# Layer 2 of a four-layer graph network: the rounds' start in one stage, softmax's division after the sum

## The chip, the cores and the metric

The kernel runs on one core of one Trainium2 chip. The metric is the device time of one execution, in microseconds (us); lower is better. One program holds all four layers.

## The reference, cut to what matters

3,125 nodes with 128 features, 100,000 edges sorted by destination. Layer 2 is a graph attention with three rounds; the other layers are not touched.

```python
def _gat_layer(h, d, src, dst, W0_l, W1_l, W2_l, Wa_l, N):
    t = d @ W0_l
    z = h @ W1_l
    z_i = h @ W2_l
    e = leaky_relu(concatenate([z[src], z[dst], t], axis=1) @ Wa_l)[:, 0]
    m = segment_max(e, dst, num_segments=N)
    ex = exp(e - m[dst])
    denom = segment_sum(ex, dst, num_segments=N)
    alpha = ex / denom[dst]
    z_neighbor = segment_sum(z[src] * alpha[:, None], dst, num_segments=N)
    return relu(z_i + z_neighbor)

h = attr
for l in range(3):
    h = _gat_layer(h, d, src, dst, W0[l], W1[l], W2[l], Wa[l], N)
x = _layernorm(x + h)
```

## The kernel before

Nodes lie in SBUF as 25 tiles of 128 rows by 128 features (NT = 25; seven PSUM banks of four tiles, NBANK = 7). Edges lie as 128 rows of 784 values (J = 784), so one vector operation over all edges is 128x784, and a segment that runs over a row's end needs a carry from row to row. `z` holds the layer's running features, `y` the messages' table, `kept` (DRAM) the layer's input.

Everything is written as a chain of blocks. A block gives each engine its own instruction stream, and all engines meet at its end. `dve_steps` is a block of VectorE operations, each of which waits for the one before (`link`); `load` is a block of DMAs that SyncE issues, and by default waits for.

One round of `layer_of_attention` goes:

- `turn` (L240): 25 transposes of `z` through PSUM into `t1`, drained by VectorE and ScalarE in turns.
- `linear_t` (L264): `t2` is W1 applied to `t1`, seven matmuls of 512 columns.
- `project_round` (L1625 on): 25 matmuls of `t2` with the attention vectors (two columns each, L1642), then 25 with W1 into `y` and 25 with W2 into `z` (L1649). VectorE splits the source values into three bf16 parts (`split`, L794 to L798) and copies `y` out, ScalarE copies `z` out.
- `row_logits`: streams the edge lists from DRAM and builds the logits. SyncE's first DMA of it (`lo_b<-lo_d`, L1698) marks its start in the trace.
- `segment_softmax`, `_softmax_b`: segment maxima by scans and `_carries`, exp on ScalarE (L1888), then sums by two scans (L1852, L1854), a second `_carries`, two corrections, a reciprocal (L1914) and a multiplication, all 128x784; the shares go to DRAM (`al_d`, L203).
- `pair_pass`: the weighted sum over edges, by 20 groups (NGI) of 120 items, each in three chunks. GpSimd first gathers the shares' rows (L1442, 20 indirect DMAs); TensorE turns them (L1383); VectorE splits them and multiplies them onto one-hot masks (`me`, L1341) that SyncE streams from DRAM two chunks ahead (`hi_hot`, `lo_hot`); TensorE builds (L1399), ScalarE copies out (L1367), TensorE spreads (L1415); from the third group on ScalarE takes a finished group out (`take`, L1358) and GpSimd scatters it to `agg` in DRAM (L1448, two per group). `take(g)` waits for the scatter of group g-3.
- `load` of `agg` (1,600 KB, L203), then `z + agg` (L2152) and relu (L2153) over all nodes.

Ahead of the rounds: `z` is a copy of `x`, `x` is stored to `kept` (waited for), and the 18 pieces of the layer's weights are loaded (waited for). Behind them: `kept` is loaded, added, and `layer_norm` follows (first instruction L364).

## Time and profile before

| what | value |
|---|---|
| runs | 5406.11, 5416.52, 5424.2 us; median 5416.52 |
| profiled execution | 5414.84 us, of which its span is 5413.1 us |
| TensorE (matmul) busy | 3396.1 us, 63% of the span |
| VectorE busy | 3604.1 us, 67% |
| ScalarE busy | 1226.9 us, 23% |
| GpSimd busy | 2066.2 us, 38% |
| granted TensorE clock, mean | 0.768 of 2.4 GHz |
| DMA | 1040.10 MB, 192 GB/s over the span |

The span runs from the first instruction to the last. Layer 2 lies between 1910 and 4105 us. The profile's own chain of work covers only the last layer norm, because blocks meet at barriers; so the stretches between blocks are read from the timeline, and stages from tables of stretches. A busy share over the whole span is a mean over stages with different limits.

### The profile page before, as it was taken

What the parts mean: (1) busy time and instruction counts of PE and PEld (TensorE: products, weight loads), DVE (VectorE), ACT (ScalarE), POOL (GpSimd) and SP (SyncE); (2) the same over time, 40 slices, a digit from 0 to 9 for tenths busy, and PEclk for the clock granted to TensorE, in tenths of its full rate; (3) what the DMA queues carried; (4) which work ended last, traced back from release to release, by engine and by line L of the source; (5) the groups of instructions that cost most, each with busy time, mean ns of one, the idle gap of its engine ahead of it and who ended that gap; (6) DMA issues with size and microseconds to landing.
All of it is one profiled execution on the core that took longest, in us unless ns stands there. A gap on an engine that the chain in (4) does not pass through costs nothing. (4 is left out here: it accounts for less than half of the span.)

```text
span 5413.1 us, 121565 instructions
## 1 busy us (share of the span) xinstructions
PE 3396.1 (63%) x45122; PEld 2837.2 (52%) x45123; DVE 3604.1 (67%) x7791; ACT 1226.9 (23%) x1757; POOL 2066.2 (38%) x2007
## 2 busy tenths in 40 slices
PE   1554444325599556699775997749992666109991
PEld 0343333323599532699524997319981555108881
DVE  3579998763655459655397553876542999548885
ACT  0111111102366200466202663006650000000000
POOL 0677777760211020111101111211112777777772
PEclk9765555558799878799897998879995555559995
DMA  3468888860577248677395774857762777444441
GB/s 65 107 169 253 257 260 273 264 200 3 204 281 283 84 137 214 220 277 287 111 263 176 282 280 146 228 165 284 280 220 59 224 221 221 149 123 129 122 119 48
DMA packets 466847, 1040.10 MB, mean 192 GB/s; under 512 B 77241, under 2 KB 252559, under 8 KB 435544
## 3 DMA queue, kind: packets, MB, share of 16 engines
q1 hardware_dynamic: 384632, 882.78, 50.0%
q0 software_dynamic: 63968, 119.13, 8.7%
q10 hardware_dynamic: 17856, 32.51, 1.6%
q8 instruction: 303, 4.96, 0.4%
q14 instruction: 88, 0.72, 0.0%
HBM read 815.09 MB, written 223.99 MB: 192 GB/s over the span
## 5 line engine op out<-in xcount | busy, mean ns | idle before, releaser
L724 POOL DMA_INDIRECT rows<-table,idx_now x1568 | 1577.1, 1006 | 521.6 <-issue 455.9
L1341 DVE TENSOR_TENSOR me<-hi_hot,e 128x2000 bf16<-128x2000 bf16 x720 | 820.7, 1196 | 631.9 <-DMA hi_hot<-m_d 503.9
L1367 ACT COPY mix<-ps 128x500 f32<-128x500 f32 x960 | 952.4, 1152 | 771.0 <-PE ps L1399 768.6
L1399 PEld LDWEIGHTS ps<-me,lo_hot 128*128 128x128 bf16 x28800 | 779.8, 96 | 83.4 <-DVE me L1341 44.7
L1399 PE MATMUL ps<-me,lo_hot 128*128 128x50 bf16 x28800 | 786.7, 186 | 53.4 <-DVE me L1341 40.8
L1415 PE MATMUL ps<-mix,y 128*128 128x240 f32 x3000 | 645.9, 369 | 2.0 <-ACT mix L1367 1.1
L1415 PEld LDWEIGHTS ps<-mix,y 128*128 128x128 f32 x3000 | 556.1, 190 | 36.4 <-ACT mix L1367 1.7
L1448 POOL DMA_INDIRECT agg<-by_item,to_node x120 | 157.4, 1312 | 1036.9 <-ACT by_item L1358 1000.9
L1054 DVE TENSOR_SCALAR lo_hot<-iota_l,lo_s 128x128 bf16<-128x128 bf16 x2400 | 410.6, 285 | 0.0
L1200 PE MATMUL ps<-ident,rows 128*128 128x128 f32 x784 | 201.7, 408 | 326.1 <-DMA rows<-table,idx_now 325.8
L1740 DVE SCALAR_TENSOR_TENSOR prod<-hi_b,hi_p,ps 96x784 bf16<-96x784 bf16 x384 | 391.6, 1020 | 8.1 <-DMA hi_b<-hi_d 5.6
L1561 PE MATMUL ps<-u,lo_hot 128*128 128x100 bf16 x2352 | 252.7, 273 | 213.2 <-DVE hi_mask L1584 212.5
L1208 PE MATMUL ps<-ident,scan 128*128 128x128 f32 x784 | 202.3, 410 | 251.9 <-DVE scan L1143 251.8
L1143 DVE TENSOR_TENSOR_SCAN scan<-mask,scan,ps 128x512 f32<-128x512 bf16 x196 | 249.6, 1273 | 158.6 <-PE ps L1200 156.7
L1200 PEld LDWEIGHTS ps<-ident,rows 128*128 128x128 f32 x784 | 141.2, 211 | 369.7 <-DMA rows<-table,idx_now 225.8
L748 ACT COPY idx_now<-idx_a 128x4 int32 (+1 forms) x392 | 75.8, 195 | 1069.0 <-DMA rows<-table,idx_now 982.3
L1183 ACT COPY back<-ps 128x512 f32<-128x512 f32 x196 | 114.9, 586 | 887.6 <-PE ps L1208 887.6
L1755 PE MATMUL ps<-prod,row_sel 96*128 96x392 bf16 x768 | 225.8, 381 | 126.6 <-DVE prod L1740 124.9
L1208 PEld LDWEIGHTS ps<-ident,scan 128*128 128x128 f32 x784 | 149.1, 215 | 284.4 <-DVE scan L1143 262.7
L1442 POOL DMA_INDIRECT share_rows<-al_d,tile_i x60 | 65.8, 1097 | 593.0 <-POOLq L180 549.2
L1561 PEld LDWEIGHTS ps<-u,lo_hot 128*128 128x128 bf16 x2352 | 171.7, 120 | 222.6 <-issue 222.6
L910 DVE TENSOR_SCALAR ind<-iota_w,rel_a 128x256 f32<-128x256 f32 x784 | 245.8, 375 | 58.2 <-PE ps L812 50.6
(383 smaller groups left out, 4695.0 us busy)
## 6 DMA issues: line engine op xcount, KB each, us to landing
lo_hot<-l_d SPq DMA_DIRECT2D x240, 1280.0 KB
hi_hot<-m_d SPq DMA_DIRECT2D x240, 500.0 KB, 6.4
l_d<-lo_hot SPq DMA_DIRECT2D x120, 640.0 KB, 4.0
lo_b<-lo_d SPq DMA_DIRECT2D x192, 392.0 KB, 6.4
hi_b<-hi_d SPq DMA_DIRECT2D x192, 294.0 KB, 5.3
scan_d<-back SPq DMA_DIRECT2D x196, 256.0 KB, 3.6
ahead<-rows ACTq DMA_DIRECT2D x124, 256.0 KB
early<-ahead SPq DMA_DIRECT2D x124, 256.0 KB, 2.7
```

The source lines that it names most:

```text
L724: nc.gpsimd.indirect_dma_start(out=self.rows[:, t, :], out_offset=None, in_=table, in_offset=bass.IndirectOffsetOnAxis(ap=self.idx_now[:, ...
L910: last = nc.vector.tensor_scalar(ind, self.iota_w[:], self.rel_a[:, col], None, ALU.is_equal)
L1054: v.tensor_scalar(self.lo_hot[:, g - 1, n], self.iota_l[:], self.lo_s[:, here], None, ALU.is_equal)
L1143: v.tensor_tensor_scan(out=scan[:, g % 2, :], data0=self.mask[:, g, :], data1=ps[:, (g % 2) * BANK:(g % 2 + 1) * BANK], initial=scan[:, (g ...
L1200: last = nc.tensor.transpose(ps[:, at:at + P], self.rows[:, g * G + k, :], self.ident[:])
L1208: last = nc.tensor.transpose(ps[:, at:at + P], scan[:, g % 2, k * P:(k + 1) * P], self.ident[:])
L1341: last = v.tensor_tensor(me[:, s, n], hi_hot[:, s], self.e3[:, n, ch * CI:(ch + 1) * CI].rearrange("p (n t) -> p n t", t=2).unsqueeze(2).t ...
L1367: nc.scalar.copy(mix[:, g % 2, :, :, b * BI:(b + 1) * BI].rearrange("p h r i -> p i h r"), ps[:, at:at + BI * HIREL].rearrange("p (i h r) ...
L1399: last = nc.tensor.matmul(ps[:, at:at + HIREL], lo_hot[:, s, item, :], me[:, s, part, item // 2, :, item % 2], start=part == 0, stop=part ...
L1415: last = nc.tensor.matmul(ps[:, y_at(a):y_at(a) + REL * GI], rows[:, h, :], mix[:, a, h].rearrange("p r i -> p (r i)"), start=h == 0, stop ...
L1561: nc.tensor.matmul(ps[:, at:at + ku * NT], self.lo_hot[:, h, c], u3[:, n].rearrange("p k i -> p (k i)"), start=n == 0, stop=n == 2)
L1740: v.scalar_tensor_tensor(out=prod[:, p % 2], in0=hi_b[:, s, p % 2, :].rearrange("p (h c) -> p h c", h=2), scalar=self.hi_p[0:PH, 0:1], in1 ...
```

## The change

1. **The start of a round** is one block, `round_start`. SyncE reads `agg` in seven pieces of up to four tiles, each with its own semaphore. VectorE adds each tile, scaled by the reciprocal of its node's sum, to `z`; TensorE turns a bank of four tiles; ScalarE applies relu on the way out of PSUM (a plain copy in round 0, which has no `agg`); TensorE multiplies each tile once with a 258-column matrix: W1, W2, and W1 applied to the two attention vectors. Six PSUM banks take products; VectorE copies even tiles out, ScalarE odd ones, three copies each. VectorE comes to its even tiles behind all of its additions. The split of the source values comes last.
2. **The 258-column matrices** are made once, ahead of the rounds, in a small block (three transposes, a copy, three matmuls, a copy). The store to `kept` and the weights' load are no longer waited for where they are issued.
3. **Softmax** stores exp itself and returns; the sums' scans, carries, corrections, reciprocal and multiplication over edges are gone from there.
4. **In `pair_pass`** (with `sums`), SyncE loads exp, VectorE scans it once (128x784), carries it over rows with the help of two TensorE matmuls, and corrects it; SyncE stores the totals ahead of the third chunk's masks; GpSimd, behind its 20 gathers, gathers the total of each node's last edge with 25 indirect DMAs. The scratch is the second half of `mix`, so ScalarE waits for the store before group 1. 
5. **The end** loads `agg`, then `kept` behind it, adds by tiles with the scale, and does relu and the last addition in one operation.

```diff
-    def project_round(self, x_t, h_t, w, att, w_own):
+    def round_start(self, w, later):
+        product = lambda i: (2 + i % PRODS) * BANK
...
+                if later:
+                    @block.sync
+                    def _(sp):
                         for b in range(NBANK):
+                            i = slice(4 * b, 4 * b + len(tiles(b)))
+                            sp.dma_start(agg[:, i, :], self.agg.rearrange("(i p) f -> p i f", p=P)[:, i, :]).then_inc(self.agg_in[b].sem, 16)
 
                 @block.vector
                 def _(dve):
+                    if later:
+                        link(v.reciprocal(self.den_n[:], self.den_n[:]))
+                        for b in range(NBANK):
+                            dve.wait_ge(self.agg_in[b].sem, agg0[b] + 16)
+                            for i in tiles(b):
+                                last = v.scalar_tensor_tensor(out=z[:, i, :], in0=agg[:, i, :], scalar=self.den_n[:, i:i + 1],
+                                                              in1=z[:, i, :], op0=ALU.mult, op1=ALU.add)
+                            last.then_inc(self.z_added.sem, 1)
+                    for i in range(0, NT, 2):
+                        at = product(i)
+                        dve.wait_ge(self.tile_made.sem, product0 + i + 1)
+                        v.tensor_copy(y[:, i, :], ps[:, at:at + D])
+                        v.tensor_copy(z[:, i, :], ps[:, at + D:at + 2 * D])
+                        v.tensor_copy(uv[:, i, :], ps[:, at + 2 * D:at + 2 * D + 2]).then_inc(self.even_out.sem, 1)
...
                     v.tensor_copy(self.v1[:], uv[:, :, 1]).then_inc(self.v_made.sem, 1)
+                    self.split(link, uv[:, :, 0], [self.u96[:, n, 0:NT] for n in range(PARTS)], rest[:])
+
+                @block.tensor
+                def _(pe):
+                    for b in range(NBANK + 1):
...
+                            for n, i in enumerate(tiles(b)):
+                                at = b % 2 * BANK + n * P
+                                last = nc.tensor.transpose(ps[:, at:at + P], z[:, i, :], self.ident[:])
+                            last.then_inc(self.z_turned.sem, 1)
...
+                        pe.wait_ge(self.t_made.sem, made0 + b)
+                        for i in tiles(b - 1):
+                            before = i - PRODS
+                            if before >= 0:
+                                out, out0 = (self.odd_out, odd0) if before % 2 else (self.even_out, even0)
+                                pe.wait_ge(out.sem, out0 + before // 2 + 1)
+                            nc.tensor.matmul(ps[:, product(i):product(i) + 2 * D + 2], t1[:, i * P:(i + 1) * P], w, start=True, stop=True).then_inc(
+                                self.tile_made.sem, 1)
...
@@ _pair_pass @@
             def _(sp):
+                if sums is not None:
+                    sp.wait_ge(self.loaded.sem, stored_shares)
+                    sp.dma_start(ex, sums).then_inc(self.sum_in.sem, 16)
                 for ch in range(NCH):
                     s = ch % 2
+                    if ch == 2 and sums is not None:
+                        sp.wait_ge(self.sum_made.sem, sum_made0 + 1)
+                        sp.dma_start(total_d, total).then_inc(self.sum_kept.sem, 16)
...
+                def segment_totals():
+                    self.link(dve, v.memset(self.den_n[:], 1.0))
+                    self.link(dve, v.memset(self.carry_row[0:1, 0, :], 0.0))
+                    dve.wait_ge(self.sum_in.sem, sum_in0 + 16)
+                    v.tensor_tensor_scan(out=total, data0=self.b["go_f"][:], data1=ex, initial=0.0,
+                                         op0=ALU.mult, op1=ALU.add).then_inc(self.sum_scanned.sem, 1)
...
+                if sums is not None:
+                    pool.wait_ge(self.sum_kept.sem, sum_kept0 + 16)
+                    for i in range(NT):
+                        nc.gpsimd.indirect_dma_start(
+                            out=self.den_n[:, i:i + 1], out_offset=None, in_=self.sums_d, bounds_check=EP - 1, oob_is_err=False,
+                            in_offset=bass.IndirectOffsetOnAxis(ap=self.last_n[:, i:i + 1], axis=0)).then_inc(self.sum_back.sem, 16)
...
@@ _softmax_b @@
+        if lg_d is None:
+            self.load([(by_b(al_d, n), l[:, n, :]) for n in range(k)], wait=False)
+            return
+
...
@@ layer_of_attention @@
-            with self.scope():
-                t1, t2 = self.nodes("t1", "t2")
-                self.turn(t1, z)
-                self.linear_t(t2, [(w1[:, r, :], t1)])
-
-                self.project_round(t1, t2, w1[:, r, :], att[:, r, :], w2[:, r, :])
+            self.round_start(w[:, r, :], r > 0)
...
-            self.pair_pass(shares[0], y)
-            with self.scope():
-                agg = self.sb("agg", [P, NT, D])
-                self.load([(agg[:], self.agg.rearrange("(i p) f -> p i f", p=P))])
-
-                @self.dve_steps
-                def _(link):
-                    link(v.tensor_tensor(view(z), view(z), agg[:], ALU.add))
-                    link(v.tensor_scalar(z[:], z[:], 0.0, None, ALU.max))
-
+            self.pair_pass(shares[0], y, sums=True)
```

## Rows read from the trace of the kernel before

**Rows 1.** Table of stretches: us, busy us of each engine (instructions), clock, DMA share, GB/s
```profile
2866.00:2904.00 38.00, 4.04 (x16) 2.58 (x16) 26.12 (x27) 0.86 (x1) 0.00 (x0) 0.50 0.03 11
2904.00:3350.00 446.00, 403.16 (x8260) 382.86 (x8260) 233.67 (x245) 242.87 (x260) 74.83 (x60) 0.95 0.71 256
```
**Rows 2.** Timeline of softmax's second half: start, us, engine, what, idle before and its releaser
```profile
2882.80 1.79 DVE L1852 TENSOR_TENSOR_SCAN f_b<-b_go_f,l_b 128x784 f32<-128x784 bf16 x1 [1.86 <-PEq L180]
...
2890.74 0.98 DVE L1905 TENSOR_TENSOR m_b<-f_b,g_b 128x784 f32<-128x784 f32 x1 [0.53 <-PEq L180]
...
2901.44 0.34 SPq L203 DMA_DIRECT2D al_d<-l_b  x1
...
2904.95 1.01 POOL L1442 DMA_INDIRECT share_rows<-al_d,tile_i  x1 [181.08 <-POOLq L180]
```
**Rows 3.** Timeline of the start of the second round
```profile
2633.68 0.69 SPq L203 DMA_DIRECT2D agg<-agg  x1
2642.50 3.49 DVE L2152 TENSOR_TENSOR z<-z,agg 128x3200 f32<-128x3200 f32 x1 [21.09 <-PEq L180]
...
2648.38 5.20 PE L240 MATMUL ps<-ident,z 128*128 128x128 f32 x25 [26.48 <-PEq L180]
...
2669.82 0.18 DVE L1657 COPY v<-ps 128x25 f32<-128x25 f32 x1 [9.33 <-PE ps L1642]
...
2671.01 0.18 DVE L798 CAST u<-rest 128x25 bf16<-128x25 f32 x1
...
2682.72 0.75 ACT L1669 COPY z<-ps 128x512 f32<-128x512 f32 x2 [0.31 <-PE ps L1649]
2683.91 0.34 SPq L1698 DMA_DIRECT2D lo_b<-lo_d  x1
```
**Rows 4.** Timeline: 34 matmuls of 240 columns, and 25 tile operations of layer norm
```profile
3318.34 13.94 PE L1415 MATMUL ps<-mix,y 128*128 128x240 f32 x68
...
4097.90 6.49 DVE L379 TENSOR_SCALAR z<-z,stat 128x128 f32<-128x128 f32 x25
```
**Rows 5.** DMA issues by line: count, KB each, median us from issue to landing
```profile
early<-ahead SPq DMA_DIRECT2D x124, 256.0 KB, 2.7
```
**Rows 6.** Table of stretches of 1 us, after TensorE began at 2648.38
```profile
2653.00:2654.00 1.00, 0.57 (x5) 0.34 (x3) 0.90 (x2) 0.50 (x1) 0.00 (x0) 0.97 0.00 0
...
2664.00:2665.00 1.00, 1.00 (x7) 1.00 (x6) 0.00 (x0) 0.00 (x0) 0.00 (x0) 0.50 0.00 0
```
**Rows 7.** Timeline ahead of and at the start of round 0
```profile
1910.55 0.38 SPq L203 DMA_DIRECT2D kept<-x  x1
1918.03 0.82 SPq L203 DMA_DIRECT2D w<-in_L_gnn_W  x2
...
1926.01 0.44 SPq L203 DMA_DIRECT2D dist<-in_L_gnn_Wa  x1
...
1966.87 0.33 SPq L1698 DMA_DIRECT2D lo_b<-lo_d  x1
```
**Rows 8.** Timeline behind the last round
```profile
4063.63 0.68 SPq L203 DMA_DIRECT2D agg<-agg  x1
...
4090.74 4.93 DVE L364 BATCH_NORM_STATS2 stats<-z 128x6 f32<-128x128 f32 x25 [0.52 <-PEq L180]
```
**Rows 9.** Timeline of the pair pass's beginning, TensorE and GpSimd
```profile
2916.19 1.06 PE L1383 MATMUL ps<-ident,share_rows 120*128 120x120 f32 x4 [26.36 <-DMA share_rows<-al_d,tile_i]
...
2940.12 1.43 POOL L1442 DMA_INDIRECT share_rows<-al_d,tile_i  x1 [0.30 <-issue]
2982.72 1.90 POOL L1448 DMA_INDIRECT agg<-by_item,to_node  x1 [41.17 <-ACT by_item L1358]
```
**Rows 10.** Groups by line: the 25 gathers of layer 3, busy us, mean ns, idle before
```profile
L738 POOL DMA_INDIRECT share<-own_d,last_n x25 | 27.2, 1089 | 7.6 <-issue 7.6
```
**Rows 11.** The page's DMA queues: packets, MB, share of 16 engines
```profile
q0 software_dynamic: 63968, 119.13, 8.7%
```
**Rows 12.** Groups by line: the table loads ahead of exp
```profile
L1888 ACT ACT_TABLE_LOAD x2 | 2.6, 1283 | 200.1 <-PEq L180 200.1
```

More of the change, by code:

```diff
@@ L1265, in _, with pair_pass @@
                     self.pe_done.up()
[L1267 removed]
+    def pair_pass(self, shares_d, rows, spare=None, sums=False):
         with self.scope():
@@ L1361, in _ @@
                 for g in range(NGI):
+                    if g == 1 and sums is not None:
+                        sc.wait_ge(self.sum_kept.sem, sum_kept0 + 16)
                     if g >= 2:
@@ L1426, in turn @@
                     last.then_inc(self.merge_turned.sem, 1)
+                if sums is not None:
+                    pe.wait_ge(self.sum_scanned.sem, sum_scanned0 + 1)
+                    nc.tensor.matmul(ps[0:1, y_at(0):y_at(0) + P], total[:, J - 1:J], self.ident[:], start=True, stop=True).then_inc(
+                        self.sum_turned.sem, 1)
+                    pe.wait_ge(self.sum_scanned.sem, sum_scanned0 + 2)
+                    nc.tensor.matmul(ps[:, y_at(1):y_at(1) + 1], self.carry_row[0:1, 0, 0:P], self.ident[0:1, 0:1],
+                                     start=True, stop=True).then_inc(self.sum_turned.sem, 1)
                 turn_shares(0)
@@ L1676, in row_logits @@
+                    sc.wait_ge(self.odd_out.sem, odd0 + NT // 2)
+        self.v_made.up()
+        self.z_turned.up(NBANK)
+        self.t_made.up(NBANK)
+        self.tile_made.up(NT)
+        self.even_out.up(NT - NT // 2)
+        self.odd_out.up(NT // 2)
+        if later:
+            self.z_added.up(NBANK)
+            for t in self.agg_in:
+                t.up(16)
     def row_logits(self, to):
@@ L1951, in _ @@
                 link(self.nc.vector.tensor_copy(self.z[:], self.x[:]))
-            self.load([(kept, rows_view(self.x))])
+            self.load([(kept, rows_view(self.z))], wait=False)
         with self.scope():
```

157 lines of the change are left out of this document (116 added, 41 removed).

## The prediction

> **What bounds the kernel now.** I read the page first: no engine is busy for more than 67% of the span, so stages have to be read one by one. Second came the table of stretches, cut at the places where layer 2 passes from block to block. A pair pass takes 446 us and TensorE is busy for 403 of them [rows 1]: it is bound by TensorE, with masks streamed at 256 GB/s beside it, and the change takes nothing from it. Softmax, 38 us, has TensorE idle and VectorE busy for 26 us in a chain of linked operations [rows 1]; what is cut there comes off the time whole. The start of a round is the third kind: 50.2 us from the load of `agg` to the first DMA of `row_logits` [rows 3], in which one engine at a time works: DMA for 8.8 us, VectorE, then TensorE through three blocks. The timeline shows this order, and no part of it lies beside another stage. So nearly everything that the change removes is on the path; what has to be priced is what it puts in the place.
>
> **Softmax's second half.** From the first scan over exp at 2882.80 to the issue of the store at 2901.44 are 18.64 us [rows 2]. All of it goes, three times: **55.9 us**. The store's landing was waited for before (issue 2901.44, first gather 2904.95, 3.5 us [rows 2]) and still is, by SyncE and GpSimd at the head of the pair pass: 0.
>
> **What the pair pass takes up.** (a) VectorE's totals: one scan of 1.79 us, a carry over rows with two TensorE steps, a correction of 1 us. Before, two scans and both directions' carries took 7.9 us (2882.80 to 2890.74 [rows 2]), so the one-directional form takes at most that, and with the load of exp ahead of it (2.7 us for 256 KB [rows 5], some 3.3 for 392) about 10 us. Cover: VectorE waits anyway until the first shares are turned, 11.2 us behind the first gather (2904.95 to 2916.19 [rows 2, 9]). Cost 0; were the cover gone, some 5. TensorE's two small matmuls stand ahead of that first turn and find it idle. (b) SyncE issues the load of exp ahead of the masks: 0.4 us, and 392 KB at 256 GB/s [rows 1] are 1.5 us in a ramp in which everything waits for DMA. The store of the totals, ahead of the third chunk's masks, waits for (a), which by then is over; as many bytes, in a gap of the stream: 0 to 1.5. (c) GpSimd's 25 gathers: 1.09 busy and 0.30 idle each [rows 10], 34.8 us. Its share gathers end at 2941.6 and its first scatter comes at 2982.7 [rows 9], a hole of 41 us, so they fit; a scatter that came later would still be waited for only by the take three groups on, some 60 us later at 446/20 us a group. On GpSimd's queue cost 0. (d) The gathers as DMA traffic: 3,200 values of 4 bytes. The trace has no such row beside a mask stream; from below 0, from above a whole packet's time each: 8.7% of 16 engines over 5413 us for 63,968 packets [rows 11] is 0.118 us of one engine, and 3,200 of them are 23.6 us of all 16, beside a stream that leaves 29% of the DMA free [rows 1]: of some 35 us that leaves 10 us, so up to 14 us late. These packets are 1.9 KB and mine 4 bytes, so I take 0.1. Sum of (a) to (d): I take 2.0 a round, **minus 6 us**; bounds 1 and 20 a round.
>
> **The start of rounds 1 and 2.** Prices: a 240-column f32 matmul is two instructions of 13.94/68 = 0.205 us at the full clock [rows 4], so 258 columns are 0.44 us; a transpose at the half clock 5.20/25 = 0.208 [rows 3], and 0.11 at the full one. All 25 tiles: 11.0 + 2.7 = 13.7 us at the full clock, 27.4 at the half one. That replaces 25 transposes, seven 512-column matmuls and 75 small ones. An addition on one tile is near layer norm's tile operation, 6.49/25 = 0.26 us [rows 4]; four are 1.04.
> Now by time from SyncE's first issue. The first 256 KB land after 2.7 us [rows 5]; the whole took 8.3 (8.8 less half a microsecond of barrier [rows 3]), so the pieces follow at about 1 us, as fast as VectorE adds. TensorE starts at 3.8. It starts at the half clock, and in the trace it got the full one about 5 us after it began (2648.38 [rows 3], 2653 [rows 6]); until then it has done half of 4.8 us, and 11.3 remain: 19.9. VectorE's additions end near 9.5, which is when it can begin on the even tiles; six products fit into PSUM before that matters, and TensorE at the half clock has just made them: 0, or up to 2 us. One microsecond goes for waits on the turned tiles. Copies out: ScalarE has per bank 0.59 for relu and twice three copies of at most 0.27 (its 128-column copy adds 0.16 to 0.59 [rows 3]), 1.5 to 2.2 us, against 2.2 for TensorE; VectorE has less. Nearly level, so 0.6 us more. Behind the last product: its copies 0.7, then the split, hidden before, now exposed: 1.4 us (2669.82 to 2671.19 [rows 3]). Barrier and issue 0.5. Sum 19.9 + 1 + 0.6 + 0.7 + 1.4 + 0.5 = 24.1 against 50.2: 26.1 each, **52 us**. Bounds: TensorE at the half clock throughout, 11.3 more; every wait hidden, 3 less.
> Relu stands where a plain copy stood, in rounds that begin behind exp. Whether it needs a table load no row shows: between 0 and two loads of 1.283 us [rows 12] a round, part of which hides behind the load of `agg`. I take 0. The Trainium skill, ScalarE: Activation LUTs, section "Table sets: the hidden batching unit", says that relu is in every set, which would make it 0.
>
> **Round 0.** Before, 1910.55 to 1966.87, 56.3 us [rows 7], of which 7.5 wait for the store. Now: store's issue 0.4, barrier 0.5; 18 issues, 1918.03 to 1926.45 [rows 7], 8.4, not hidden since the block ends with them; 0.5; memsets 1.4; 0.5; the small block, about 4.2 us (three transposes 0.7, a copy 0.6, six instructions at the half clock of at most 0.35 each, a copy, three waits); 0.5; then the stage without a load, its first 4.8 us at the half clock, 11.3 at the full one, and 1 + 0.6 + 0.7 + 1.4 + 0.5 as above, 20.3. Sum 36.7: **19.6 us**, bounds 8 and 24.
>
> **The end.** Before 4063.63 to 4090.74, 27.1 us [rows 8]. Now `agg` lands at 8.3, 25 additions take 6.5, meanwhile `kept` lands at 16.6; the last operation over 3,200 columns 3.5 (as L2152 [rows 3]), barrier 0.5: 20.6. **6.5 us**.
>
> **Sum.** 55.9 - 6 + 52 + 19.6 + 6.5 = 128.0. The profiled execution took 5414.8 us; less that, 5286.8. The runs' median is 1.7 above the profiled one: **5288.5 us**.
>
> **Rivals.**
> *The clock stays low* in the new stages. Against my 5 us: in the old stage the clock was full at 2653 and at half again at 2664, with TensorE busy throughout that microsecond [rows 6], and the new stage has its work cut by waits on pieces, turned tiles and free banks. For me: 240-column matmuls run in the pair pass at a mean clock of 0.95 [rows 1]. About 10 us at half in each of the three stages cost 5 each, half throughout 11.3 each: 5303 to 5322. Chance 0.22. The Trainium skill, TensorE: Matmul & The Clock Gate, section "What's actually happening", lets the clock fall behind idle time only; the row at 2664 doesn't agree with that, which is why this rival has the chance that it has.
> *The gathers and totals slow the masks' stream.* By (d) up to 14 us a round, and the first groups of a pair pass are where TensorE has least in store. At 10 us a round 5318. Against it: the stream is at 71% of the DMA [rows 1]. Chance 0.10.
> *The pieces of `agg` don't overlap.* Seven times 2.7 us [rows 5] are 18.9 instead of 8.3: 10.6 more in two rounds, 5309. Against it: the masks come in separate DMAs at 256 GB/s [rows 1], more than one 256 KB in 2.7 us gives. Chance 0.04. The Trainium skill, DMA: Bandwidth & Descriptors, section "Measured (HBM→SBUF, 128 partitions, SWDGE, issued from GpSimd)", asks for at least 1 MiB in a DMA; it speaks of this split, and by it the pieces would be slow.
> *Slower than before.* GpSimd's 25 gathers stand ahead of all scatters. If a gather that reads single values from `sums_d` took several times 1.39 us beside the stream, the first scatter would be late, and from the fourth group on ScalarE's take, then TensorE's turn, would stand behind it. It begins to cost from 41 + 60 = 101 us for 25, 4 us a gather, and eats the whole gain of 128/3 = 43 us a round from (101 + 43)/25 = 5.8: at 6.0 us a gather the pair pass is 49 us late each time, 3 x 49 - 128 = 19 us slower than before, about 5435. Nearest row: 1.09 [rows 10]. Chance 0.02.
> *More is gained:* all waits hidden and the full clock at once, 3 to 5 a stage, no cost in the pair pass: 5270. Chance 0.07.
>
> **How the numbers follow.** The forecast has 0.55, clock 0.22, stream 0.10, pieces 0.04, slower 0.02, more 0.07. The range from 5270 to 5322 takes in the forecast and nearly all of the first three rivals, and leaves out the slower one and parts of the others. A measurement of this kernel can tell about 0.3% (16 us) from no change; every case but one lies beyond that on the fast side: faster 0.96, same 0.02, slower 0.02.
>
> **What would show it.** Right: no scan or reciprocal over 784 columns between exp and the pair pass but the one of the totals; from the first piece of `agg` to the first DMA of `row_logits` 23 to 26 us; the table of 1 us stretches in there with the full clock from about the ninth microsecond; pair passes of 446 to 450 us; GpSimd's gathers ended before its first scatter. Wrong: a stage start of over 30 us with clock 0.50; gathers of 2 us and more; VectorE waiting for masks longer in the first groups; a table load ahead of relu; SyncE held at the totals' store while masks are due.

## The result, and the profile after

| | before | after |
|---|---|---|
| runs | median 5412.84 us (5406.11 to 5424.2, 4 runs) | median 5270.8 us (5268.7 to 5272.45, 4 runs) |
| ratio | | 0.9735, 95% interval 0.9717 to 0.9753 |
| profiled execution, span | 5413.1 us | 5266.9 us |
| granted TensorE clock, mean | 0.768 | 0.777 |

The changed kernel is 142.0 us faster; 128.0 were forecast. The two profiled executions, 5414.84 and 5268.7 us, lie 146.1 apart, because the first is 2.0 above its median and the second 2.1 below. One run of the kernel before, beside the last three kernels below, was slow (5819.31 us at a mean granted clock of 0.651) and is left out of every figure. The changed kernel's page begins so:

```profile
PE 3324.1 (63%) x44777; PEld 2779.8 (53%) x44778; DVE 3567.6 (68%) x7913; ACT 1232.2 (23%) x1847; POOL 2169.3 (41%) x2082
...
q0 software_dynamic: 66368, 119.17, 9.1%
```

TensorE has 72 us less work (3396.1 before), VectorE only 36 less, GpSimd 103 more. None of these differences is 142. What counts is where the work stood: of the 20.00 us from exp to the store in a round VectorE had been busy for 14.94, with next to nothing beside it; at the start of a round TensorE's busy time fell from 32.67 to 16.13 us and VectorE's only from 15.60 to 14.92, and what was left came to lie side by side.

**The softmax and what follows it**, the timeline of the changed kernel in the second round (answers to [rows 2]):

```profile
2805.66 0.86 ACT L1998 ACTIVATE l_b<-l_b 128x784 f32<-128x784 f32 x1 [195.35 <-PEq L186]
2806.98 0.32 SPq L209 DMA_DIRECT2D al_d<-l_b  x1
...
2809.60 1.01 POOL L1489 DMA_INDIRECT share_rows<-al_d,tile_i  x1 [156.06 <-DMA al_d<-l_b]
...
2812.50 1.79 DVE L1356 TENSOR_TENSOR_SCAN mix<-b_go_f,mix 128x784 f32<-128x784 bf16 x1 [4.29 <-DMA mix<-al_d]
...
2817.31 0.33 SPq L1318 DMA_DIRECT2D sums_d<-mix  x1
```

From exp to the store's issue are 1.32 us, where it was 20.00 in each round. From that issue to the first gather are 2.62 us, 0.9 less than the 3.5 of before: SyncE and GpSimd now wait for the landing inside the next block. The kernels below bear that out, 2.63 us in `div_only` and 2.72 in `no_totals`, which have the new wait, 3.50 in `start_only`, which has the old one. The totals are scanned, carried and stored within 8 us of the first gather.

**The start of the second round**, same kernel (answers to [rows 3]):

```profile
2589.80 3.86 SPq L1708 DMA_DIRECT2D agg<-agg  x7
...
2592.89 6.65 DVE L1718 SCALAR_TENSOR_TENSOR z<-agg,den_n,z 128x128 f32<-128x128 f32 x25 [2.72 <-DMA agg<-agg]
2594.08 2.17 PE L1742 MATMUL ps<-ident,z 128*128 128x128 f32 x8 [18.04 <-DVE z L1718]
...
2599.45 0.28 DVE L1724 COPY y<-ps 128x128 f32<-128x128 f32 x1
...
2603.39 0.60 PE L1742 MATMUL ps<-ident,z 128*128 128x128 f32 x4
...
2605.57 0.60 PE L1742 MATMUL ps<-ident,z 128*128 128x128 f32 x4
...
2612.65 0.34 SPq L1807 DMA_DIRECT2D lo_b<-lo_d  x1
```

Three engines are at work in one stretch: additions from 2592.89, transposes from 2594.08, copies from 2599.45. A bank of four tiles takes 2.18 us on TensorE (2603.39 to 2605.57). The stretch takes 22.85 us. Its stretches of 1 us (columns as in [rows 1]):

```profile
2597.00:2598.00 1.00, 1.00 (x4) 0.81 (x3) 1.00 (x5) 0.00 (x0) 0.00 (x0) 0.50 0.05 16
2598.00:2599.00 1.00, 1.00 (x4) 0.77 (x4) 1.00 (x5) 0.50 (x3) 0.00 (x0) 0.71 0.00 0
2599.00:2600.00 1.00, 1.00 (x8) 0.91 (x7) 1.00 (x7) 0.76 (x4) 0.00 (x0) 1.00 0.00 0
...
2611.00:2612.00 1.00, 0.00 (x0) 0.00 (x0) 0.74 (x6) 0.00 (x0) 0.00 (x0) 1.00 0.00 0
```

The clock is full from 2599 and stays so to the end, as it did not before [rows 6]. What TensorE did in the old stage when the clock fell, and when it rose again, the trace of the kernel before shows:

```profile
2661.04 8.75 PE L1642 MATMUL ps<-att,t 128*128 128x2 f32 x50 [0.87 <-PEq L258]
2669.65 13.26 PE L1649 MATMUL ps<-w,t 128*128 128x128 f32 x100
```

```profile
2663.00:2664.00 1.00, 1.00 (x8) 1.00 (x7) 0.00 (x0) 0.00 (x0) 0.00 (x0) 0.65 0.00 0
...
2673.00:2674.00 1.00, 1.00 (x8) 1.00 (x8) 0.55 (x1) 0.00 (x0) 0.00 (x0) 0.73 0.00 0
```

The fall came within the matmuls of two columns (25 of them, two instructions each), and the full clock came back about 4 us after those of 128 columns began. TensorE had also stood idle twice shortly before the fall, for 0.98 and 0.87 us between blocks. The new stage has no matmuls of two columns: the attention vectors are two of the 258 columns.

**All parts**, each between the same two instructions in both profiled executions; "forecast" is the prediction's term:

| stretch | before | after | gained | forecast |
|---|---|---|---|---|
| exp to the store's issue, 3 rounds | 20.00 each | 1.33, 1.32, 1.33 | 56.0 | 55.9 |
| that issue to the load of `agg` (pair pass) | 445.84, 443.98, 444.77 | 444.63, 446.70, 444.23 | -1.0 | -6 |
| load of `agg` to `row_logits`, rounds 1 and 2 | 50.23, 50.93 | 22.85, 23.59 | 54.7 | 52 |
| store of `kept` to `row_logits`, round 0 | 56.32 | 38.56 | 17.8 | 19.6 |
| last load of `agg` to layer norm | 27.11 | 20.86 | 6.25 | 6.5 |
| sum of what the change touches | | | 133.8 | 128.0 |
| `row_logits`, 3 rounds | 181.66, 179.50, 184.49 | 178.35, 174.97, 184.98 | 7.35 | 0 |
| layers ahead and behind | 1910.55, 1322.36 | 1907.63, 1320.21 | 5.1 | 0 |

So of the 146 us between the two profiled executions 134 lie in the changed stretches and 12 in stretches whose code is the same. Those 12 include the 4.1 us by which the two executions lie farther apart than the medians.

### The profile page after: what moved, and what is told of

The parts are those of the page before. It is cut to its first block and busy times, and to the rows that moved or that the text cites. A ratio compares the mean times of both kernels' runs of the same rounds, so it can differ in the third digit from the quotient of the medians.

```text
span 5266.9 us, 121026 instructions
## 1 busy us (share of the span) xinstructions
PE 3324.1 (63%) x44777; PEld 2779.8 (53%) x44778; DVE 3567.6 (68%) x7913; ACT 1232.2 (23%) x1847; POOL 2169.3 (41%) x2082
## 3 DMA queue, kind: packets, MB, share of 16 engines
q0 software_dynamic: 66368, 119.17, 9.1%
## 5 line engine op out<-in xcount | busy, mean ns | idle before, releaser
L1864 PE MATMUL ps<-prod,row_sel 96*128 96x392 bf16 x768 | 218.4, 370 | 133.8 <-DVE prod L1849 132.7
```

## The experiments

The kernel before was timed again beside each group of kernels. Its median was 5414.25 us (7 runs) beside `div_only`, `start_only`, `no_totals` and `one_piece`, 5410.12 (15 runs) beside `gathers_x2`, `gathers_x3`, `warm` and `control`, and 5417.86 (8 runs) beside `prelude`, `head` and `best`. A ratio compares the means of a kernel's runs and of these. The changed kernel was not timed again with them, so a difference of a few microseconds between medians of different groups says little; the stretches say more.

### 1 and 2. Each half of the change alone

`div_only`: `project_round`, `turn` and `linear_t` and the old loads with their waits are back; the softmax's division and the totals are as changed. Against the changed kernel, in part:

```diff
-            self.round_start(w[:, r, :], r > 0)
...
+                self.turn(t1, z)
+                self.linear_t(t2, [(w1[:, r, :], t1)])
+                self.project_round(t1, t2, w1[:, r, :], att[:, r, :], w2[:, r, :])
```

> Only the division is moved: softmax stores exp, the pair pass makes the totals, and the sum over nodes is scaled tile by tile; the start of a round stays as it was. Theory A (the parts are independent and both as the two traces show): softmax gives 18.7 us in each of three rounds, 56, the pair pass takes back 1 in all, and 25 tile operations (6.65 us) plus a reciprocal in place of one addition (3.5) take back 3 x 3.5 = 10.5: 44 us less than before, 5368. Theory B (the pair pass costs 2 us a round, as forecast): 39 us less, 5374. Theory C (the totals' gathers and stores slow the mask stream): 14 us and less. Row_logits tells a fourth thing: if its stretches are 175 to 185 us here as in both traces, its length has nothing to do with the new start.

`start_only`: the new start; the softmax divides as before, the nodes' sums are 1.

```diff
-        if lg_d is None:
-            self.load([(by_b(al_d, n), l[:, n, :]) for n in range(k)], wait=False)
-            return
...
+            link(v.memset(self.den_n[:], 1.0))
...
-            self.pair_pass(shares[0], y, sums=True)
+            self.pair_pass(shares[0], y)
```

> Only the start of the rounds, the prologue and the end are new; softmax divides by edges as before, the scale is 1 and the pair pass makes no totals. Theory A (independent parts): 17.8 for round 0, 27.4 for each later one, 6.3 at the end, 79 us less than before, 5334. With div_only this should add up to the 142 of the whole change, plus the 10.5 that div_only pays for its additions: 44 + 79 + 10 = 133. Theory B (the new start also shortens row_logits, by the 7.4 us that the two traces differ there): 86 less, and row_logits in mean 179.4 instead of 181.9 us. Theory C (row_logits differs from execution to execution): its three stretches fall anywhere from 175 to 185.

Measured: `div_only` 5355.89 us (5351.69 to 5359.78), ratio 0.9895, 95% 0.9878 to 0.9911, so 58.4 less. `start_only` 5324.85 us (5319.32 to 5333.56), ratio 0.9833, 95% 0.9817 to 0.985, so 89.4 less. Together 147.8, against 142.0 for the whole: within the scatter of these medians the halves add up, and neither needs the other. In the stretches: `div_only` gains 56.0 in softmax, its pair passes are 443.93, 443.73 and 443.67, and the starts of its rounds 52.15 and 52.06, since 25 scaled additions (6.65 us) take the place of one of 3.49 [rows 3]. `start_only` has 23.14 and 22.61 us at the starts, 38.05 in round 0, 20.92 at the end, as the changed kernel does. `div_only` came out 12 us under the 5368 us of theory A: a start costs 1.5 us more than before, where 3.5 were priced; its pair passes are 1.1 us shorter than before, not longer; and the layers ahead ended 5.5 us earlier (1905.00 against 1910.55), which its edit doesn't touch. `start_only` came out 9 us under the 5334 of theory A; its profiled execution, the longest of its four, took 5333.56.

Within the start, the new form does two things at once: TensorE has half the work (16.13 us busy for 32.67), and the engines and the load overlap. No kernel has the one without the other, so how the 27 us of a start split between them is not shown.

### 3 and 4. What the totals cost, and where

`no_totals` makes no sums, so its messages are not divided.

```diff
+            link(v.memset(self.den_n[:], 1.0))
...
-            self.pair_pass(shares[0], y, sums=True)
+            self.pair_pass(shares[0], y)
```

> The whole change without the segment totals: the pair pass neither loads exp, scans, stores nor gathers, and the scale is 1, so the messages are not divided by their sums. Its difference from the whole change (5270.8) is the price of all that the pair pass took up. Theory A (forecast: 2 us a round, from the load of exp in the ramp and the totals' store): 6 us less, 5265. Theory B (what the two traces show: pair passes of 444.6, 446.7, 444.2 us against 445.8, 444.0, 444.8 before, of which 0.9 is gained at the head): 3 to 4 us less. Theory C (it hides wholly): the same within 2.

Measured: 5265.36 us (5256.64 to 5275.22), ratio 0.9721, 95% 0.9705 to 0.9738. That is 5.4 us under the changed kernel's median, 1.8 a round. By its profile the pair passes are 440.70, 443.66 and 439.52, 3.9 a round less than with totals, in an execution whose `row_logits` were longer. Over more kernels the difference shrinks: the 21 pair passes of the seven kernels that make the totals once have a mean of 445.1 us, the nine of the kernel before, `control` and `start_only` 444.4, and these wait 0.9 us longer for the store, so that the totals come to 1.6 a round. They thus cost between 1.6 and 3.9 us a round. They do not delay GpSimd: the first scatter comes 80.69 us behind the store of the shares without totals and 80.50 with them.

`head` tests whether the cost is SyncE's, which with totals waits for the shares' store before it issues a mask.

```diff
-                if sums is not None:
-                    sp.wait_ge(self.loaded.sem, stored_shares)
-                    sp.dma_start(ex, sums).then_inc(self.sum_in.sem, 16)
...
                     sp.dma_start(hi_hot[:, s].rearrange("p n c t -> p (n c t)"),
                                  self.m_d[:, ch * CI * HIREL:(ch + 1) * CI * HIREL]).then_inc(self.m_in[s].sem, 16)
+                    if ch == 0 and sums is not None:
+                        sp.wait_ge(self.loaded.sem, stored_shares)
+                        sp.dma_start(ex, sums).then_inc(self.sum_in.sem, 16)
```

> The changed kernel with one wait moved: SyncE issues the pair pass's first mask load before it waits for the store of the shares, and the segment totals' load right behind it. Theory A (the kernel without totals had a pair pass shorter by 3.9 us because SyncE no longer held the first masks behind the store): 1 to 3 us a round back, so pair passes of 442 to 444 us and 5262 to 5268 us. Theory B (those 3.9 us are the totals' other work, VectorE's three instructions of some 1 to 1.8 us ahead of the masks' doubles, the turn of two columns and the 25 gathers): pair passes of 445 us as in the changed kernel, 5271 us.

Measured: 5272.27 us (5267.4 to 5281.56), ratio 0.9739, 95% 0.9718 to 0.976; pair passes 445.12, 445.01, 445.38. That is theory B's figure, and nothing of theory A's 1 to 3 us a round is seen. The cost then lies in the totals' other work; which part of it was not separated.

### 5 and 6. GpSimd's gathers, the rival that ends slower

A pair pass of the changed kernel on GpSimd, the first and the last gather of a total and the first scatters (answers to [rows 9]):

```profile
2846.48 1.95 POOL L1495 DMA_INDIRECT den_n<-sums_d,last_n  x1 [0.30 <-issue]
...
2885.98 1.05 POOL L1495 DMA_INDIRECT den_n<-sums_d,last_n  x1 [0.30 <-issue]
2887.48 1.83 POOL L1501 DMA_INDIRECT agg<-by_item,to_node  x1 [0.44 <-issue]
2889.62 1.02 POOL L1501 DMA_INDIRECT agg<-by_item,to_node  x1 [0.31 <-issue]
2907.12 1.91 POOL L1501 DMA_INDIRECT agg<-by_item,to_node  x1 [16.48 <-ACT by_item L1395]
```

The 25 gathers fill the hole: 40.55 us, 1.62 each. They end at 2887.03, just in time: the first scatter follows ScalarE's copy of the group, which ended at 2886.60, by 0.88 us, as it did before (0.87).

They are not alike: some are busy for 1.0 us and some for 1.9. What goes with the long ones is VectorE's product onto the masks:

```profile
2850.61 3.42 DVE L1378 TENSOR_TENSOR me<-hi_hot,e 128x2000 bf16<-128x2000 bf16 x3 [0.22 <-DVE e L805]
```

```profile
2852.99 1.92 POOL L1495 DMA_INDIRECT den_n<-sums_d,last_n  x1 [0.30 <-issue]
2855.21 0.99 POOL L1495 DMA_INDIRECT den_n<-sums_d,last_n  x1 [0.30 <-issue]
```

Of the 25 here, 19 have such a product beside their first microsecond and take 1.43 us of busy time in the mean; the six that have none take 1.00, none over 1.01. In the kernel with three times the gathers, where VectorE stops at 2983.8, all from 2984.21 on take 0.99 or 1.00, the first of them with the DMA engines still at a share of 0.93. So the length goes with VectorE's work, not with the stream; no kernel varied it on purpose.

Two kernels repeat each gather into a tile that nobody reads.

```diff
-                    for i in range(NT):
+                    for to, i in [(to, i) for to in (self.den_n, *(self.den_x[:, j, :] for j in range(1))) for i in range(NT)]:
                         nc.gpsimd.indirect_dma_start(
-                            out=self.den_n[:, i:i + 1], out_offset=None, in_=self.sums_d, bounds_check=EP - 1, oob_is_err=False,
+                            out=to[:, i:i + 1], out_offset=None, in_=self.sums_d, bounds_check=EP - 1, oob_is_err=False,
...
```

> The changed kernel with each of the 25 gathers of the segment totals made twice in a pair pass; the second 25 go to a tile of their own that nobody reads, so the result is left as it is. Theory A (GpSimd has slack behind the gathers: the first scatters come late, the pieces' stream ahead of them is held by the ring of 3 result tiles, and the pass takes back what it lost): a round's 25 gathers take some 40.6 us in the changed kernel and fill the idle stretch exactly, so 25 more put the first scatter 40 us late; the slack taken in the prediction was a further 60 us, so the pair pass stays within 2 us of 445.2 and the time at 5271 to 5276. Theory B (the stretch has no slack, each gather more is a gather later at the end): 3 x 40.6 = 122 us more, 5393 us.

> As the one before with each gather made three times, 75 in a pair pass. Theory A: the first scatter some 81 us late, 60 us of it covered, so about 21 us a pair pass more, 63 us in all, 5334 us. Theory B: 3 x 81.2 = 244 us more, 5514 us. The step from two to three times 25 gathers, 40.6 us a pass if nothing covers it, tells where the cover ends.

| 25 gathers times | median us | first scatter of the second round behind the store, us | pair passes |
|---|---|---|---|
| 0 | 5265.36 | 80.7 | 440.70, 443.66, 439.52 |
| 1 | 5270.8 | 80.5 | 444.63, 446.70, 444.23 |
| 2 | 5288.62 (5275.55 to 5292.23) | 120.2 | 447.61, 447.21, 449.16 |
| 3 | 5320.8 (5313.72 to 5323.08) | 158.6 | 460.26, 459.54, 461.65 |

Ratios 0.9779 (95% 0.9764 to 0.9794) and 0.9835 (0.9819 to 0.9851). Theory A holds in kind, though `gathers_x2` lies above its 5271 to 5276. With twice the gathers the first scatter is 39.7 us late and the pair pass 2.8 us longer (the median says 17.8 in all, its profiled execution being the fastest of the four, so up to 6 a round); with three times it is 78.1 late and 15.3 longer, so some 63 us are covered, 60 had been taken. The cover is not clean: it lets through 3 to 6 us before it ends. Where the cover ends, the timelines of the kernel with three times the gathers show it on ScalarE and then on TensorE:

```profile
2970.28 3.95 ACT L1407 COPY mix<-ps 128x500 f32<-128x500 f32 x4 [2.44 <-PE ps L1439]
2998.23 0.37 ACT L1396 COPY by_item<-ps 120x256 f32<-120x256 f32 x1 [23.99 <-DMA agg<-by_item,to_node]
...
2999.72 0.49 PE L1439 MATMUL ps<-me,lo_hot 128*128 128x50 bf16 x8 [16.91 <-ACT mix L1407]
```

ScalarE's take of the fourth group waits 23.99 us for the scatter three groups back, and TensorE stands 16.91 us for a copy queued behind that take. This is the slower rival's mechanism, at the place the prediction gave it; at 1.62 us a gather the kernel is some 60 us from it.

### 7. One load of `agg` in place of seven

```diff
-                        for b in range(NBANK):
-                            i = slice(4 * b, 4 * b + len(tiles(b)))
-                            sp.dma_start(agg[:, i, :], self.agg.rearrange("(i p) f -> p i f", p=P)[:, i, :]).then_inc(self.agg_in[b].sem, 16)
+                        sp.dma_start(agg[:], self.agg.rearrange("(i p) f -> p i f", p=P)).then_inc(self.agg_in[0].sem, 16)
...
+                        dve.wait_ge(self.agg_in[0].sem, agg0[0] + 16)
                         for b in range(NBANK):
-                            dve.wait_ge(self.agg_in[b].sem, agg0[b] + 16)
```

> The whole change with agg loaded by one DMA of 1600 KB in each later round instead of seven. Theory A (the pieces overlap and let the adds and TensorE begin early): additions begin at 8.3 us instead of 3.1 behind the issue, and all behind them moves by as much: 5.2 us later in two rounds, 10 us slower than the whole change, 5281. Theory B (pieces each pay their own fixed cost, so one load is the better): the same or faster, 5265 to 5271. Theory C (TensorE or the copies out bound the stage, not the arrival): 0 to 4 slower.

Measured: 5279.11 us (5277.05 to 5284.76), ratio 0.9755, 95% 0.9739 to 0.9771; the starts take 27.45 and 28.14 us in place of 22.85 and 23.59. In its timeline the first addition comes 7.88 us behind the issue, not 3.09:

```profile
2585.69 0.69 SPq L1706 DMA_DIRECT2D agg<-agg  x1
2593.57 6.65 DVE L1716 SCALAR_TENSOR_TENSOR z<-agg,den_n,z 128x128 f32<-128x128 f32 x25 [7.58 <-DMA agg<-agg]
```

The pieces overlap and give 4.6 us a start. That is the rival "the pieces don't overlap" refuted. The Trainium skill, DMA: Bandwidth & Descriptors, section "Measured (HBM→SBUF, 128 partitions, SWDGE, issued from GpSimd)", asks for at least 1 MiB in a DMA; here pieces of 256 KB win. The 1 us stretches show no loss of bandwidth either: the DMA engines were busy for about 6 us in both kernels (2591 to 2597 with pieces, 2587 to 2593 with one load), and with pieces the first tiles could be worked on in that time.

### 8. The half clock at the start of a round

`warm` gives TensorE six 256-column matmuls to do while `agg` is on its way; their result is overwritten.

```diff
+                    for _ in range(WARM if later else 0):
+                        nc.tensor.matmul(ps[:, 0:2 * P], self.ident[:], self.iota_w[:], start=True, stop=True)
```

> The changed kernel with 6 matmuls of 256 columns added at the start of rounds 1 and 2, on tiles that are there anyway, while the sums over messages are on their way from memory; their result is overwritten. In the changed kernel the clock is 0.50 for the first 5 us of TensorE's work there and 1.00 after. Theory A (the clock rises with TensorE's own work, and the half clock in these 5 us is on the path): the start of a round goes from 23.2 to some 20.8 us, 5266 us in all. Theory B (VectorE's 25 products, 6.65 us, and the copies of the banks set the pace there, not the clock): the granted clock is 1.00 earlier, and the start stays at 22.5 to 23.6 us, 5271 us.

Measured: 5274.03 us (5269.87 to 5278.2), ratio 0.975, 95% 0.9737 to 0.9763. Its 1 us stretches show that the clock was full before the first bank's transposes (in the second round, at 2601.49), and not in the midst of the products:

```profile
2599.00:2600.00 1.00, 1.00 (x4) 0.82 (x3) 0.00 (x0) 0.00 (x0) 0.00 (x0) 0.50 0.35 81
2600.00:2601.00 1.00, 0.92 (x3) 0.34 (x1) 0.71 (x3) 0.00 (x0) 0.00 (x0) 0.72 1.14 337
2601.00:2602.00 1.00, 0.51 (x4) 0.42 (x4) 1.00 (x5) 0.00 (x0) 0.00 (x0) 1.00 0.94 272
```

And yet the starts take 24.23 and 22.67 us where the changed kernel takes 22.85 and 23.59. In the first of them `agg` came later (4.61 us behind the issue for 3.09); from the first addition to `row_logits` they take 19.57 and 19.70 us, for 19.76 and 20.46. The timeline says what took the clock's place:

```profile
2600.29 6.65 DVE L1719 SCALAR_TENSOR_TENSOR z<-agg,den_n,z 128x128 f32<-128x128 f32 x25 [4.29 <-DMA agg<-agg]
...
2606.86 0.28 DVE L1725 COPY y<-ps 128x128 f32<-128x128 f32 x1
...
2607.46 1.14 PE L1755 MATMUL ps<-w,t 128*128 128x258 f32 x4 [1.22 <-DVE uv L1727]
```

VectorE takes no product out before its additions end, at 2606.94; TensorE at the full clock has filled the six banks by then and waits 1.22 us. Theory B holds: the half clock is hidden behind the additions.

### 9 and 10. Round 0

The timeline of the changed kernel there (answers to [rows 7]):

```profile
1905.32 1.83 DVE L2065 COPY z<-x 128x3200 f32<-128x3200 f32 x1 [0.50 <-PEq L366]
1907.63 0.39 SPq L209 DMA_DIRECT2D kept<-z  x1
1908.42 4.63 SPq L209 DMA_DIRECT2D w<-in_L_gnn_W  x2
...
1920.52 0.43 SPq L209 DMA_DIRECT2D dist<-in_L_gnn_Wa  x1
1921.46 0.23 DVE L2239 MEMSET v_n<- 128x200 f32 x1 [14.31 <-PEq L186]
...
1927.07 1.94 PE L1742 MATMUL ps<-ident,z 128*128 128x128 f32 x8 [0.72 <-PEq L2250]
```

The first two weight loads take SyncE 4.63 us to issue, where they took 0.82 with the store landed [rows 7]. The other kernels show that this goes with the store: in the eight that issue them right behind it they take 4.62 to 4.64 us, and `div_only`, which waits for its landing, has

```profile
1912.49 0.82 SPq L209 DMA_DIRECT2D w<-in_L_gnn_W  x2
```

`prelude` issues the weights first, six loads in place of 18, and the store behind them; the memsets share the small block.

```diff
-            self.load([(kept, rows_view(self.z))], wait=False)
...
-        self.load([pair for r in range(rounds) for pair in (
...
+                @block.sync
+                def _(sp):
+                    for to, of in pairs:
+                        sp.dma_start(to, of).then_inc(self.loaded.sem, 16)
+                    sp.dma_start(kept_d, view(z)).then_inc(self.kept_out.sem, 16)
```

> The changed kernel with the start of round 0 rearranged: the loads of weights for the three rounds are 6 in place of 18 and are issued ahead of the store of the kept nodes, not behind it, and the memsets stand in one block with the building of the 258-column matrix instead of a block of their own. In the changed kernel round 0 takes 38.56 us from that store's issue to the first mask's load against 37 forecast, and its first weight load is issued behind the store, with an instruction of 4.63 us. Theory A (the queue's issuing and the block boundary are on the path): the last weight load is issued 8 to 10 us earlier, and the stretch falls by 8 to 12 us to some 29 us: 5261 us. Theory B (the stretch hangs on the transfers' landing, or the kept store at the end collides with the loads of masks): 36 to 39 us, 5269 to 5272 us.

Measured: 5260.56 us (5254.04 to 5274.13), ratio 0.972, 95% 0.9697 to 0.9742.

```profile
1904.05 1.83 DVE L2070 COPY z<-x 128x3200 f32<-128x3200 f32 x1 [0.50 <-PEq L367]
1906.36 0.93 SPq L2250 DMA_DIRECT2D w<-in_L_gnn_W  x2
...
1909.45 0.49 SPq L2251 DMA_DIRECT2D kept<-z  x1
...
1913.76 0.17 DVE L2275 TENSOR_TENSOR dist<-dist 128x3 f32<-128x3 f32 x1 [5.94 <-DMA dist<-in_L_gnn_Wa]
...
1917.50 1.94 PE L1745 MATMUL ps<-ident,z 128*128 128x128 f32 x8 [0.72 <-PEq L2246]
...
1935.51 0.34 SPq L1812 DMA_DIRECT2D lo_b<-lo_d  x1
```

From the copy into `z` to `row_logits` it is 31.46 us in place of 40.87 (1905.32 to 1946.19): 9.4 us. Its median is the lowest of the study, 10.2 us under the changed kernel's and 11.7 under that of `head`, which ran beside it and starts round 0 as the changed kernel does; but the intervals of the ratios overlap, so the gain rests on the stretch, which `best` repeats (31.32 us) and `head` does not have (40.20). The edit does three things at once, the order, 6 loads for 18, and one block less. SyncE's issuing of weights fell from 12.5 to 3.0 us; of that the first two loads, which no longer stand behind the store, are 3.7 (0.93 for 4.63). The shares of the rest were not separated.

`best` has the edits of `prelude` and `head`.

> Both edits of the two kernels before in one. If both theories A hold, 5253 to 5260 us; with the start of round 0 alone 5261 us; with neither 5271 us.

Measured: 5263.17 us (5253.81 to 5275.57), ratio 0.9723, 95% 0.9699 to 0.9748, as `prelude` alone within the scatter, which agrees with what `head` showed.

### 11. The kernel before once more

> The kernel before once more, unchanged, for a second profile of the stretches that the change does not touch. Theory A (the 12 to 14 us beyond the edited stretches are how the masks' stream and the layers ahead of it fell in the two profiled executions): the three passes of row logits lie anywhere in 175 to 187 us each, as in the five profiles so far, and their sum differs from the first profile's 545.7 by up to 10 us; the edited stretches (softmax tail 20.0, start of a round 50 to 51, start of round 0 56.3, end 27.1) return within 1 us. Theory B (the change itself shortened the row logits): their sum is 545.7 within 2 us again.

`control` is the kernel before, unchanged. Measured: 5414.06 us (5406.33 to 5417.88), ratio 1.0005, 95% 0.9993 to 1.0017. Its edited stretches came back: softmax 20.0, starts 50.05 and 51.20, round 0 56.04, end 27.34; pair passes 443.23, 442.57 and 447.22. `row_logits` took 180.76, 183.84 and 182.79, in sum 547.4, by the sum alone what theory B said, though the passes changed by up to 4.3 us each. The stretches of `row_logits` in the second round, before, control and after:

```profile
2683.91:2863.41 179.50, 126.65 (x510) 40.43 (x510) 167.77 (x258) 0.00 (x0) 27.12 (x28) 0.90 0.95 253
```

```profile
2680.03:2863.87 183.84, 133.86 (x510) 43.88 (x510) 168.32 (x257) 0.00 (x0) 26.98 (x28) 0.85 0.92 248
```

```profile
2612.65:2787.62 174.97, 122.45 (x510) 39.81 (x510) 166.46 (x257) 0.00 (x0) 27.29 (x28) 0.91 0.97 260
```

Same instructions, DMA busy for 0.92 to 0.97 of it, and the longer the pass the lower the rate (260, 253 and 248 GB/s): it seems to last as long as its lists take to come, though nothing varied that. The ten kernels with the new start have sums of 532.9 (`prelude`) to 556.0 (`no_totals`), on both sides of 545.7 and 547.4, and `start_only`, whose start is the changed one, 554.0. The mean of the ten is some 544. So most of the 7.35 us can be scatter; a small shift could hide in it.

## Why the prediction was right or wrong

**The step that failed** is in "Sum": it adds up what the change edits and takes the rest of the program at nothing, without a reason, while between the two profiles the rest gave 12.4 us. Among the terms that it does have, the one sized most wrongly is the pair pass: minus 6 was taken and minus 1.0 measured. The mechanism was right: 128.0 us were placed in the edited stretches, and 133.8 were found there. Term by term:

- *Softmax's second half, 55.9:* 56.0, in each of the kernels that leave it out.
- *What the pair pass takes up, 6:* 1.0 by the two profiles, 0.7 a round over the means of more kernels. This term was too large, by a step that had been left at 0: the store's landing gave back 0.9 us a round (2.62 in place of 3.50 to the first gather). The totals themselves cost 1.6 to 3.9 a round, by which comparison one takes, and 2.0 were taken. Within one profile pair passes differ by up to 4.65 us (442.57 and 447.22 in `control`), so this is as near as it can be read.
- *(c), GpSimd's gathers, 34.8 us into a hole of 41:* they took 40.55, since a gather needs 1.62 us in the mean, not 1.39; the row it was taken from, in layer 3, has no product onto masks on VectorE beside it. The cost of 0 on GpSimd's queue was right: the first scatter came no later than without the totals, and behind it there are 60 us of slack by the estimate and some 63 by the runs.
- *(d), the packets:* one gather of 128 values is 32 packets, not 128: 2,400 more on queue q0 for 75 gathers (66,368 against 63,968 [rows 11]). What they cost the DMA engines can't be read from the queue's share, which went from 8.7% to 9.1%: with 2,400 packets more still it is 8.8% (`gathers_x2`), with 4,800 more 8.7% (`gathers_x3`), and in `div_only`, with as many as the changed kernel, 8.6%. The upper bound of 23.6 us a round counted four times the packets there were; how far below it the cost lies is not shown.
- *The start of rounds 1 and 2, 24.1:* 22.85 and 23.59. Loads and first addition took 3.1 us (2.7 forecast), TensorE began at 4.3 (3.8) and had the full clock 5 us later in the second round and 6 in the third (5 forecast). The microsecond for waits and the 0.6 for copies were not needed: VectorE and ScalarE keep up with 2.18 us a bank. This is the 0.5 to 1.2 us a start. The bank itself was priced at 2.2, the split at 1.4 (1.3 measured).
- *Round 0, 36.7:* 38.56. Within it "18 issues, 8.4" was too small: they took 12.5 us (1908.42 to 1920.95), because the store that is no longer waited for was ahead of them; the first two took 4.63. About half of the 7.5 us saved by not waiting was paid there. Behind them, from 1920.95 to `row_logits`, it took 25.2 us where 27.4 were forecast, which hid half of that error.
- *The end, 20.6:* 20.86.
- *Relu's table load, 0:* no table load stands ahead of relu in the changed kernel's starts. The rule cited from the Trainium skill's ScalarE: Activation LUTs, "Table sets: the hidden batching unit", agrees with that.

**The sum's miss is 17.7 us** (5288.5 less 5270.8). Of it 3.7 are the starting point: a fourth run brought the median of the kernel before from 5416.52 to 5412.84. 14.0 are the gain, 142.0 for 128.0. The profiles, which lie 4.1 farther apart than the medians, put 5.8 into the terms above and 12.4 into stretches that the change leaves alone: `row_logits` 7.35, the layers ahead 2.9, those behind 2.15. The experiments show scatter of that size for `row_logits`. For the layers ahead they show something less plain: both profiles of the kernel before have the copy into `z`, the first instruction of layer 2, at 1908.25 and 1908.34, the eleven profiles of other kernels at 1897.78 to 1907.90. Why these instructions, the same in all, should start layer 2 some 5 us earlier in a changed program is open; two profiles on one side are few, and the transfers' or the buffers' place was not varied. So the forecast of the parts was better than that of the whole. The measured median lay 0.8 us above the range's lower end and one of the four runs below it (5268.7), and that the median is inside is luck: the range had been drawn from the change's own unknowns and had no term for what untouched stretches do between two programs.

**The rivals.** *The clock stays low:* no; it rose 5 to 6 us into TensorE's work in each stage and did not fall again, and `warm` shows that even these are worth under 1 us (0.2 and 0.8 from the first addition on). The rival rested on the fall to half at 2664 [rows 6]. "Busy throughout" there meant matmuls of two columns, which the new stage does not have; that they caused the fall, and not the two short idle times before, is a reading of the trace and was not tested. The rule cited from the Trainium skill, TensorE: Matmul & The Clock Gate, "What's actually happening", is neither borne out nor contradicted by the new stage. *The masks' stream slowed:* no, the pair pass of the changed kernel has its 0.71 of the DMA as before [rows 1]:

```profile
2806.00:3252.00 446.00, 402.98 (x8264) 382.94 (x8264) 237.33 (x251) 242.96 (x261) 109.10 (x85) 0.96 0.71 257
```

*The pieces don't overlap:* no, they give 4.6 us a start. *Slower by GpSimd:* the mechanism is real and was shown with three times the gathers. *More is gained:* its time, 5270, came true, but not by its cause: the starts gained 0.5 to 1.2 us over the forecast, not 3 to 5.

## What to carry to other kernels

A chain of short blocks, each bound by another engine, is worth rewriting as one stage by tiles even where the page shows no engine that bounds the kernel: 50.2 us became 23, with half the work on TensorE and nearly the same on VectorE. Once the engines overlap, speeding one of them up gives only what the others don't cover; here TensorE's clock gave under 1 us. A store that nobody waits for can still hold up the issues behind it (4.63 us for 0.82); put loads that are needed soon ahead of it. When forecasting a change of 2 to 3%, add to the range what the untouched stretches do from one profile to the next: here the sum of `row_logits` lay anywhere from 532.9 to 556.0 us, and the parts can be right and the sum still miss. And ask of a reference row what stood beside it: the gathers' price came from a place where VectorE did other work.

## What the runs showed of the hardware

- Two weight loads issued right behind a store of 1,600 KB took SyncE 4.62 to 4.64 us in eight kernels, and 0.82 in the three where the store had landed (the kernel before, `control`, `div_only`), though they neither wait on a semaphore nor share its data.
- An indirect gather of 128 single values took GpSimd's queue 1.62 us on average in the pair pass; it was busy for 1.0 us where no product onto the masks stood beside it on VectorE and for up to 1.9 where one did. It made 32 packets.
- TensorE's clock rose from 1.2 to 2.4 GHz while it worked, whether on real tiles (from 2594.08, full at 2599) or on matmuls whose result is thrown away (from 2595.69, full at 2601). In the kernel before it fell to 1.2 GHz within a run of 50 matmul instructions of two columns (from 2661.04, at half from 2664).
- Seven DMAs of 256 KB landed as fast as VectorE could add them (25 additions in 6.65 us without a wait between them), against 7.88 us to the first addition for one DMA of 1,600 KB.
